# First K regrouped inside SBUF, diagonal transfers ahead of K's, one projection moved in front of the rounds, in an attention kernel on eight cores

**Profile.** The page is one execution under the profiler, slowest core; times in us unless marked ns, Lnnn a source line. Parts: engine busy times, 40 slices in busy tenths (PEclk is TensorE's granted clock), DMA queues, the critical chain, the costliest instruction groups (busy, mean ns, idle before and its releaser), DMA issues.

```text
span 210.3 us, 4060 instructions; the slowest of 8 cores (205.9 to 210.3 us)
## 1 busy us (share of the span) xinstructions
PE 158.2 (75%) x1598; PEld 130.6 (62%) x1598; DVE 122.7 (58%) x215; ACT 89.1 (42%) x149; POOL 77.8 (37%) x91
## 2 busy tenths in 40 slices
PE   7739999919997276950894299119998699798694
PEld 6635868617885156840882298019886587686693
DVE  0093376285938982922395578026999998815431
ACT  2191687214591760850183438003665567403300
POOL 7140590000280280493056008800650898490000
PEclk9966999997999666997599569856999999999969
DMA  5999964901691042179025602995410773163614
GB/s 89 300 284 342 326 225 128 224 2 50 165 205 37 23 133 47 53 156 249 19 77 102 152 3 81 199 232 130 111 53 22 177 174 121 62 122 59 224 53 150
DMA packets 26531, 28.17 MB, mean 134 GB/s; under 512 B 5296, under 2 KB 17456, under 8 KB 26512
## 3 DMA queue, kind: packets, MB, share of 16 engines
q1 hardware_dynamic: 25552, 26.33, 47.7%
q0 software_dynamic: 960, 1.57, 3.3%
HBM read 11.64 MB, written 8.39 MB: 95 GB/s over the span
## 4 chain that ended last, share of the span: by engine, by line
PE 22%; DMA 20%; SPq 18%; issue 16%; DVE 15%; ACT 5%; POOL 3%; DVEq 0%; ACTq 0%; POOLq 0%
SPq L181 8%; DMA kd<-kt 7%; PE ps_s L375 7%; SPq L177 5%; DMA kt_in<-k_scratch 5%; DVE split L628 4%; DMA vs<-in_k_aff_t 4%; DMA k_scratch<-ks 4%; PE ps_a L346 4%; PE ps_p L357 3%; SPq L173 3%; PE ps_a L357 2%; ACT ks L500 2%; DVE kt L667 2%; PE ps_p L346 2%
## 5 line engine op out<-in xcount | busy, mean ns | idle before, releaser
L831 POOL TENSOR_TENSOR weights<-ex,inv 128x512 f32<-128x512 f32 x16 | 17.0, 1061 | 87.2 <-issue 60.7
L375 PE MATMUL ps_s<-kd,kt 128*32 128x128 f32 x512 | 22.4, 347 | 28.7 <-DMA kd<-kt 28.7
L346 PE MATMUL ps_p<-split,wo 128*128 128x512 f32 (+1 forms) x168 | 36.7, 377 | 4.8 <-DVE xs L749 2.7
L375 PEld LDWEIGHTS ps_s<-kd,kt 128*32 128x32 f32 x512 | 18.8, 140 | 32.6 <-DMA kd<-kt 30.8
L346 PEld LDWEIGHTS ps_p<-split,wo 128*128 128x128 f32 x168 | 29.5, 202 | 10.4 <-DVE xs L749 3.3
L346 PE MATMUL ps_p<-split,wk 128*128 128x512 f32 x120 | 31.4, 418 | 5.5 <-ACT ks L500 5.5
L515 ACT ACTIVATE ex<-ex 128x512 f32<-128x512 f32 x16 | 10.1, 629 | 50.4 <-DVE ex L700 50.4
L346 PEld LDWEIGHTS ps_p<-split,wk 128*128 128x128 f32 x120 | 23.7, 202 | 11.7 <-ACT ks L500 6.8
L667 DVE COPY kt<-kt_in 128x512 f32<-128x512 f32 x16 | 13.0, 850 | 22.3 <-DMA kt_in<-k_scratch 22.2
L526 ACT ACTIVATE pt<-weights 32x512 f32<-32x512 f32 x32 | 20.1, 629 | 8.8 <-DVE weights L726 8.6
L693 DVE TENSOR_REDUCE mx<-ps_s 128x32 f32<-128x512 f32 x16 | 11.0, 687 | 17.5 <-PE ps_s L375 17.4
(11 more groups left out here) (60 smaller groups left out, 213.5 us busy)
## 6 DMA issues: line engine op xcount, KB each, us to landing
k_scratch<-ks SPq DMA_DIRECT2D x16, 256.0 KB, 2.6
kt_in<-k_scratch SPq DMA_DIRECT2D x16, 256.0 KB, 5.1
out<-xs SPq DMA_DIRECT2D x16, 256.0 KB, 2.6
kd<-kt SPq DMA_DIRECT2D x28, 128.0 KB, 2.5
xs<-in_x SPq DMA_DIRECT2D x3, 1024.0 KB, 17.9
oc<-ot SPq DMA_DIRECT2D x30, 64.0 KB, 2.6
oc<-ot POOLq DMA_DIRECT2D x18, 64.0 KB, 5.9
ot<-in_k_w_t SPq DMA_DIRECT2D x4, 256.0 KB, 8.3
```

The source lines that it names most:

```text
L346: last = nc.tensor.matmul(bank, w[:, a, i, P * c:P * c + P], moving, start=(i == 0 and a == d), stop=(i == C - 1 and a == 1))
L375: last = nc.tensor.matmul(ps_s[32 * pair:32 * pair + 32, q % 2, P * u:P * u + P], kt[:, tok:tok + 2, :].rearrange("p t h -> p (t h)"), kd[ ...
L831: nc.gpsimd.tensor_tensor(prob[:, r, :].rearrange("p (n j) -> p n j", j=H), ex[:, r, :].rearrange("p (n j) -> p n j", j=H), inv[:, r, :].u ...
```

**Starting point.**

| | before |
|---|---|
| time, median of 3 (lowest, highest) | 213.1 us (212.71, 213.59) |
| profiled execution, its own time | 212.06 us |
| its span on the slowest core | 210.3 us |
| TensorE busy in the span | 158.2 us, 75% |
| VectorE busy | 122.7 us, 58% |
| ScalarE busy | 89.1 us, 42% |
| GpSimd busy | 77.8 us, 37% |
| mean granted TensorE clock, medians of the dies | 0.878 and 0.844 |
| chain that ended last: TensorE, DMA, SyncE's queue | 22%, 20%, 18% |

**Task.**

```python
def modulated_linear(x, s, aff_w, aff_b, w, b):
    style = s @ aff_w.T + aff_b
    w_mod = w[None, :, :] * style[:, None, :]
    demod = jax.lax.rsqrt(jnp.sum(w_mod * w_mod, axis=2) + EPS)
    w_mod = w_mod * demod[:, :, None]
    return jnp.einsum('bni,boi->bno', x, w_mod) + b
...
kx = modulated_linear(x, s, k_aff_w, k_aff_b, k_w, k_b)
kx = kx.reshape(B, N, H, D)                       # H = 16, D = 32
q = k = v = kx
scores = jnp.einsum('bnhd,bnjd->bnhj', q, k) / math.sqrt(D)
A = jax.nn.softmax(scores, axis=-1)
out = jnp.einsum('bnhj,bnjd->bnhd', A, v).reshape(B, N, F)
return x + modulated_linear(out, s, o_aff_w, o_aff_b, o_w, o_b)
```

**Patch.**

- SyncE's program: the transfers of `diagonal` are put ahead of K's stores, loads and the regroups of the output in each round; K is stored in two halves for each batch (`keep_k(b, n)`) in place of four quarters.
- `projection(2 * C)`, the first of batch 2, runs in front of the rounds; `FILLS` names the projections of each round anew (round 3 has one). ScalarE evicts the last K projection of a round at the end of that round, not in the next.
- The first K goes from `ks` straight to `kt_in`, by ten transfers of SyncE and six of GpSimd, without HBM.
- The layouts of `k_scratch`, `ks` and `oc` become (group, chunk, position), and the last batch has a layout of its own in `ot` and `oc`, so that the regroups move runs of 2 KB (1 KB in the halves of the last batch).
- VectorE: `add_eps` of the output's factors comes before the copies of heads, `inverse_root` and the last two `weight_low` after round 0; in the tail two `finish` change places with splits.

```diff
@@ -64,8 +64,8 @@
 WARM_UPS = 9
 ROUNDS = NQ // 2
-FIRST_FILL = 2 * C
-FILLS = [[FIRST_FILL + 2 * r, FIRST_FILL + 2 * r + 1] for r in range(ROUNDS)]
+FOUR_BANKS = 2 * C
+FILLS = [[9, 10], [11, 12], [13, 14], [15], [16, 17], [18, 19], [20, 21], [22, 23]]
 SPLITS = {0: ("k", B - 1), 3: ("o", 0), 5: ("o", 1), 7: ("o", 2)}
@@ -84,7 +84,7 @@
     x_v = x.rearrange("b (c p) n -> b c p n", p=P)
     out_v = out.rearrange("b (c p) n -> b c p n", p=P)
     wk_v = k_w_t.rearrange("(c p) o -> c p o", p=P)
-    k_scratch = nc.dram_tensor("k_scratch", (B, C, P, N), F32, kind="Internal").ap()
+    k_scratch = nc.dram_tensor("k_scratch", (B, P, G, C, P), F32, kind="Internal").ap()
     with ExitStack() as ctx:
         def sb(name, shape, dtype=F32):
@@ -101,7 +101,7 @@
         xs = sb("xs", [P, B, C, N])
         split = sb("split", [P, 2, 2, C, N], F32R)
-        ks = sb("ks", [P, 2, C, N])
+        ks = sb("ks", [P, 2, G, C, P])
         kt_in = sb("kt_in", [P, H, P])
         kt = sb("kt", [P, P, H])
         kd = sb("kd", [P, G, 2 * PAIRS, BLK])
@@ -112,12 +112,14 @@
         weights = sb("weights", [P, 2, 2, 512])
         pt = sb("pt", [P, 2, G, OCT, P])
         ot = sb("ot", [P, 2, H, P])
-        oc = sb("oc", [P, C, N])
+        oc = sb("oc", [P, G, C, P])
         prob, turned = weights[:, 0, :, :], weights[:, 1, :, :]
         wk_t = ot[:, 0, :, :].rearrange("p h t -> p (h t)").rearrange("p (c f) -> p c f", c=C)
         wk_sq = ot[:, 1, :, :].rearrange("p h t -> p (h t)").rearrange("p (c f) -> p c f", c=C)
-        wo_t = oc
+        wo_t = oc[:, :, :, :].rearrange("p g c t -> p g (c t)")
+        ot_last = ot[:, (B - 1) % 2, :, :].rearrange("p h t -> p (h t)").rearrange("p (s h t) -> p s h t", s=2, h=H)
+        oc_last = oc[:, :, :, :].rearrange("p g c t -> p (g c t)").rearrange("p (s g c t) -> p s g c t", s=2, g=G, c=C)
         wo_sq = weights[:, :, :, :].rearrange("p a r f -> p (a r) f")
         aff = vs[:, :, :].rearrange("p u f -> p (u f)").rearrange("p (m k f) -> p m k f", m=2, k=SC)
...
@@ -165,21 +168,34 @@
         def half_of(tile, half):
             return by_group(tile)[:, :, HALF * half:HALF * half + HALF]
-        def k_store(eng, b, c):
-            return eng.dma_start(k_scratch[b, c], ks[:, b % 2, c, :])
+        def k_store(eng, b, n):
+            blocks = slice(2 * n, 2 * n + 2)
+            return eng.dma_start(k_scratch[b][:, :, blocks, :], ks[:, b % 2, :, blocks, :])
+        def first_kt_dma(eng, hh, g):
+            return eng.dma_start(kt_in[32 * g:32 * g + 32, HC * hh:HC * hh + HC, :], ks[32 * hh:32 * hh + 32, 0, g, :, :])
         def kt_load(eng, b, g):
-            src = k_scratch[b].rearrange("c (h d) n -> d (c h) n", d=D)
-            return eng.dma_start(kt_in[32 * g:32 * g + 32, :, :], src[:, :, P * g:P * g + P])
+            src = k_scratch[b].rearrange("(hh d) g c t -> d hh g (c t)", d=D)
+            dst = kt_in[32 * g:32 * g + 32, :, :].rearrange("p (hh c) t -> p hh (c t)", c=C)
+            return eng.dma_start(dst, src[:, :, g, :])
         def kd_dma(eng, r, g):
             rows, k = slice(32 * g, 32 * g + 32), 2 * r % Q
             return eng.dma_start(kd[rows, g, :, :].rearrange("p n f -> p (n f)"),
                                  kt[rows, QT * k:QT * k + 2 * QT, :].rearrange("p t h -> p (t h)"))
-        def oc_dma(eng, b, hh, g, t0=0, t1=P):
-            return eng.dma_start(oc[32 * hh:32 * hh + 32, :, P * g + t0:P * g + t1],
-                                 ot[32 * g:32 * g + 32, b % 2, hh:H:HC, t0:t1])
+        def oc_dma(eng, b, hh, g):
+            return eng.dma_start(oc[32 * hh:32 * hh + 32, g, :, :], ot[32 * g:32 * g + 32, b % 2, HC * hh:HC * hh + HC, :])
+        def oc_last_dma(eng, half, hh, g):
+            return eng.dma_start(oc_last[32 * hh:32 * hh + 32, half, g, :, :],
+                                 ot_last[32 * g:32 * g + 32, half, HC * hh:HC * hh + HC, :])
+        def operand(kind, b, i, half):
+            if kind == "k":
+                return xs[:, b, i, :]
+            return oc[:, :, i, :] if half is None else oc_last[:, half, :, i, :]
         block = ctx.enter_context(nc.Block())
@@ -201,16 +217,21 @@
                 for b in range(2, B):
                     sp.dma_start(xs[:, b, :, :], x_v[b].rearrange("c p n -> p c n")).then_inc(x_loaded[b], DMA)
-            def keep_k(b, c):
-                sp.wait_ge(s["proj_out"], C * b + c + 1)
-                k_store(sp, b, c).then_inc(k_stored[b], DMA)
+            def keep_k(b, n):
+                sp.wait_ge(s["proj_out"], C * b + 2 * n + 2)
+                k_store(sp, b, n).then_inc(k_stored[b], DMA)
+            def regroup_first():
+                sp.wait_ge(s["proj_out"], C)
+                for hh, g in OF_SP:
+                    first_kt_dma(sp, hh, g).then_inc(kt_landed[0], DMA)
             def regroup_k(b):
-                sp.wait_ge(k_stored[b], C * DMA)
-                if b > 0:
-                    sp.wait_ge(s["kt_ready"], Q * b)
+                sp.wait_ge(k_stored[b], 2 * DMA)
+                sp.wait_ge(s["kt_ready"], Q * b)
                 for g in range(G):
                     kt_load(sp, b, g).then_inc(kt_landed[b], DMA)
...
@@ -244,33 +265,29 @@
                 sp.dma_start(out_v[b, c], xs[:, b, c, :]).then_inc(s["stored"], DMA)
             load()
-            for c in range(C):
-                keep_k(0, c)
-            regroup_k(0)
-            for c in range(C):
-                keep_k(1, c)
+            regroup_first()
+            keep_k(1, 0)
+            keep_k(1, 1)
+            regroup_k(1)
             diagonal(1)
-            regroup_k(1)
-            for c in range(3):
-                keep_k(2, c)
+            keep_k(2, 0)
             diagonal(2)
-            keep_k(2, 3)
+            keep_k(2, 1)
+            diagonal(3)
             regroup_k(2)
-            diagonal(3)
+            regroup_out(0)
             keep_k(3, 0)
+            diagonal(4)
             keep_k(3, 1)
-            regroup_out(0)
-            keep_k(3, 2)
-            diagonal(4)
-            keep_k(3, 3)
+            diagonal(5)
             regroup_k(3)
-            diagonal(5)
             regroup_out(1)
             store(0, 0)
             diagonal(6)
-            for c in range(1, C):
-                store(0, c)
+            store(0, 1)
+            store(0, 2)
             diagonal(7)
+            store(0, 3)
             regroup_out(2)
             for c in range(C):
                 store(1, c)
...
@@ -429,6 +446,7 @@
             pe.wait_ge(s["factors_o"], 3)
             projection(C + 3)
+            projection(2 * C)
             for r in range(ROUNDS):
                 scores(2 * r)
...
@@ -494,10 +511,13 @@
                 _, b, c, _ = ITEMS[p]
                 act.wait_ge(s["proj_ps"], p + 1)
-                if b >= 2:
-                    act.wait_ge(k_stored[b - 2], C * DMA)
+                if b == 2:
+                    act.wait_ge(kt_landed[0], len(OF_SP) * DMA)
+                    act.wait_ge(first_kt_pool, len(OF_POOL) * DMA)
+                if b == 3:
+                    act.wait_ge(k_stored[1], 2 * DMA)
                 bank = ps_a if in_other_bank(p) else ps_p
-                nc.scalar.activation(ks[:, b % 2, c, :], bank[:, p % 2, :], ACT.Identity,
+                nc.scalar.activation(ks[:, b % 2, :, c, :], by_group(bank[:, p % 2, :]), ACT.Identity,
                                      bias=consts[:, BIAS_K + c:BIAS_K + c + 1],
                                      scale=demod[:, 0, c, b:b + 1]).then_inc(s["proj_out"], 1)
...
@@ -581,6 +605,7 @@
                 weight_high(wo, wo_t, i, "wo_hi")
             project_out(C + 2)
             project_out(C + 3)
+            project_out(2 * C)
             for r in range(ROUNDS):
                 q0, q1 = 2 * r, 2 * r + 1
@@ -590,8 +615,6 @@
                 exps(q1)
                 if r > 0:
                     attention_out(q1 - 2)
-                    if FILLS[r - 1][1] < FIRST_O:
-                        project_out(FILLS[r - 1][1])
                 values_out(q0)
                 values_out(q1)
                 spread(q0)
@@ -605,6 +628,9 @@
                             split_x(b, i)
                         else:
                             split_out(b, i)
+                for p in FILLS[r][1:]:
+                    if p < FIRST_O:
+                        project_out(p)
             attention_out(NQ - 2)
             attention_out(NQ - 1)
...
@@ -660,7 +686,10 @@
             def heads_together(q):
                 b, k = divmod(q, Q)
-                if k == 0:
+                if q == 0:
+                    dve.wait_ge(kt_landed[0], len(OF_SP) * DMA)
+                    dve.wait_ge(first_kt_pool, len(OF_POOL) * DMA)
+                elif k == 0:
                     dve.wait_ge(kt_landed[b], G * DMA)
                 if q >= Q:
                     dve.wait_ge(s["v_ps"], q - Q + 1)
@@ -769,24 +798,23 @@
             styles(1, ps_s[:, 1, :], "style_o_ps", "factors_o")
```

(78 more changed lines are left out.)

**Outcome.** The edit saved 16.5% of the run time.

The kernel after takes 178.19 us (177.66 to 179.87), the one before 213.2 us beside it (212.71 to 213.59). The ratio is 0.835, 95% interval 0.832 to 0.838: 35 us less. The forecast was 186.5 us with a range of 178 to 198, so the time lies barely above its lower edge. The profiled execution after took 177.66 us, with a span of 175.9 us on core 4.

What follows compares the result with a forecast made beforehand. The prediction took the order of SyncE's queue, not an engine, to bound the rounds. From 213.1 us it took 24 us in the rounds (130.7 to 107) and 2.6 us in front, giving 186.5 us, range 178 to 198.

Steps and rivals of the forecast that it cites:

- SyncE's queue bounds them: Rounds of attention: VectorE waits 7.31 us for K, TensorE 8.24 us for the diagonal's transfer, both behind K's stores in SyncE's queue.
- 76 us for eight rounds at 9.5 us: Rounds: VectorE's maxima follow each other in 9.51 us where nothing waits, so eight rounds take 76 us.
- 6.6 us for copies of heads: Rounds: copies of heads add 1.09 us in each of six rounds, 6.6 us.
- 14 us for splits: Rounds: four sets of splits add at most 3.50 us each, 14 us.
- a guessed 10 us of waits for transfers: Rounds: a guess of 10 us for waits on transfers that now run closer together.
- In front of the rounds: Before the first scores: sums end at 42.33, two projections of 3.0 us end at 48.5, against scores at 51.07; saves 2.6 us.
- K without HBM: In front of the rounds: K lands some microseconds earlier, but little is won because the variance needs sums ending at 42.33.
- Behind the rounds: The tail after the rounds keeps its issues one by one and was taken as unchanged.
- The way to a slower kernel: First K's sixteen small transfers land later, denser rounds keep transfers slow, extra projection adds 3 us: 216 us; slower, chance 0.03.

**Why the prediction was right about the gain and too cautious about its size.**

- **Main cause.** The rounds of attention shrank from 130.7 to 102.6 us because K is evicted earlier and the diagonal's transfers no longer stand behind K's. With both of these parts undone, and everything else of the change kept, the kernel took 207.7 us against 178.2 with them and 213 before: they make 29.5 of the 35 us. The rest, 5.5 us, is all that the other parts of the change are worth beside them: the first K, the stores in halves and the order of VectorE's work in front of the rounds were not undone one by one. What each of the two is worth depends on the other. The order of the queue alone undone costs 3.2 us, the plan of the projections with its own-round evictions alone undone costs 16.2 us. Read from the other end, with the early K missing the new order is worth 13.3 us (207.7 to 194.4), and with the old order in place the early K is worth 26.3 us (207.7 to 181.4).

- **What bounds the rounds.** The prediction said that SyncE's queue bounds them and no engine does, since transfers stand behind stores of K that wait for an eviction a round late. That holds for the kernel before: VectorE waited 17.4 us in the rounds for scores and 18.4 us for K; after, 0.9 and 6.2 us. What is left is VectorE's own work, as forecast: it is busy for 90.9 of 102.6 us. But the prediction named the order of the queue first and the eviction second, and the weights are the other way. Putting K's last eviction of each round back into its own round, with the new order in place and no extra projection in front, took the kernel from 194.4 to 180.9 us: 13.4 us by moving one instruction a round on ScalarE. The projection moved in front adds 2.7 us to that. With K evicted early the old order does little harm, because the load that stands ahead of the diagonal's transfers then goes out in time.

- **The rounds' time.** The sum was 76 us for eight rounds at 9.5 us, 6.6 us for copies of heads, 14 us for splits and a guessed 10 us of waits for transfers, 107 us in all. It measured 102.6 us, and that the sum came so close is in part luck, since its terms erred both ways. VectorE's timeline, added up from one round's first instruction to the next:

| part of the rounds | forecast, us | measured, us |
|---|---|---|
| VectorE's own work in eight rounds | 76 | 68.3 |
| copies of heads | 6.6 | 11.8 |
| splits | 14 | 12.2 |
| weight splitting moved into round 0 | none | 2.0 |
| waits, with 0.3 us up to the first instruction | 10 | 8.2 |

The 9.5 us were read from round 6, which has two `finish` of 0.75 us; the four rounds that fill with K alone have none and took 7.8 to 8.0 us, and only rounds 5 to 7 took 9.3 to 9.5. The 1.09 us for a pair of copies was the shortest on record: before, the six pairs took 1.15, 2.28, 1.09, 2.29, 1.09 and 2.80 us. The work moved into round 0 was passed over. The guess for the waits was the soundest term: 6.2 us for K, once 4.74 and once 1.50, and 0.9 each for scores and splits. The rounds make 4.4 of the 8.3 us by which the forecast lay too high; about 1 us lies in front of them and 2.7 behind.

- **In front of the rounds.** The forecast was 2.6 us for the variance put ahead of the copies of heads and for two projections at the full clock. The traces show 3.6 us on the slowest cores (first scores at 51.07 us, then at 47.44 us), with a projection more done by then. That the first projection would run at the full clock came true: the granted clock was 0.63 in that stretch before and 1.00 after. The steps were the ones named: the sums end at 41.51 us, the projection behind them waits 0.27 us in place of 4.29 and takes 3.01 us in place of 4.53. Of the 3.6 us, 0.8 were there before (those sums started at 41.38 us, then at 40.56). On other cores the stretch shrank by 1.8 to 7.9 us, so its size is not exact.

- **K without HBM.** That it brings little, since the copies of heads wait for the variance, is what the trace shows: the first copy starts at 41.64 us, straight after the variance at 41.55, with no wait for a transfer, where it waited 3.78 us for K before. Counted as before, 10.9 us from the last eviction (30.6 us) to the copy (41.5 us), K by way of HBM would have come at about 40.7 us after the eviction that now ends at 29.8 us, still in time. This was read from the traces; no kernel put the way through HBM back.

- **Behind the rounds.** The prediction took this stretch as unchanged and passed over the new order of VectorE's last `finish` instructions. It shrank from 28.6 to 25.9 us in the traces. The `finish` that frees a bank stood behind splits that waited for a transfer. Before, TensorE waited 1.72 us for it and its next two projections then took 4.64 us; after, it waits 0.32 us and they take 3.17. These 2.9 us cover the whole difference of the stretch. With that order alone put back the kernel took 1.6 us more by the medians and 2.4 by the ratios.

- **Runs of 2 KB.** The prediction gave them no term, rightly: with the old layouts put back the kernel took 178.0 us, with 25,379 packets in place of 16,547. The Trainium skill, page "DMA: Bandwidth & Descriptors", section "Why small descriptors are slow (HBM only)", says that transfers inside SBUF do not suffer from small descriptors. The kernel's time agrees; by the trace the regroups inside SBUF did land a little later with short pieces (3.2 us against 2.7). K's load from HBM did not (5.3 us with short pieces, 5.7 with long ones).

- **The way to a slower kernel** had the sixteen small transfers of the first K land late, denser rounds keep each transfer as slow as before, and the extra projection add 3 us in front. The copies of heads never waited for the first K. The diagonal's transfers did land a little later (2.9 us in the median against 2.5), but in the rounds K's load was the only transfer that VectorE still waited for, and the first scores came earlier in spite of the extra projection.

**What to carry to other kernels.**

When a queue issues in program order, follow each long wait back to the instruction that released the transfer in front of it, not only to the queue: here it was an eviction that stood one round late on an engine with time to spare (ScalarE was busy for 42% of the span), and moving it gave more than reordering the queue. What two cures for one wait are worth does not add (3.2 and 16.2 us alone, 29.5 together), so undo each alone and both together before giving either the credit. And where an engine's work between waits is known from a stage that runs undisturbed, the time after the cure can be summed from it, but kind of round by kind of round: here one round's 9.5 us stood for rounds that took 7.8 to 9.5.

**What the hardware showed that was not expected.**

The diagonal's four transfers land much later when K's load from HBM has just been issued ahead of them. In the kernel before they took 6.2 to 7.9 us from issue to landing in the two rounds where they came right behind such a load, and 2.3 to 2.6 us in the others. In the kernel after they took 6.5 to 6.8 us in round 1, the one place where they still stand behind the load, and 2.2 to 4.0 us in the others. With the order of the queue alone put back it was 4.6 to 5.1 and 6.5 to 6.8 us behind a load. With the late evictions put back as well it was 6.9 to 7.3 us behind a load, and 2.3 to 2.5 us in the round after batch 2's load, behind the output's regroup. So the new order shortened the transfers themselves and not only their wait in the queue. K's load of batch 2 varies too, with the same regroups of the output around it: 4.0 to 6.8 us to landing in the kernel after, 5.3 to 9.0 with late evictions, for a reason that stays open. The Trainium skill, page "DMA: Bandwidth & Descriptors", section "Issuing engines are not separate DMA queues", says that transfers of all engines run on the same 16 DMA engines and interleave. The traces are in keeping with that, but no run here took one of the neighbours away.

TensorE's clock gave back a part as well. Before, the scores of rounds 2 to 5 (64 records for both quarters of a round; the program has 16 matmuls for each quarter, not 64) took 3.61 to 3.64 us at a granted clock of 0.50 to 0.52, the lower of its two levels (1.2 GHz), against 1.95 us at 1.00 (2.4 GHz) in the other four rounds. In rounds 3 to 5 TensorE had been idle for 7.00 to 8.88 us just before. In round 2 it had been idle for only 2.85 us, but the projection ahead of that had run at 0.54, behind 5.51 us of idleness. After, two rounds are left of this: 3.21 us at a mean of 0.58, so mostly at the lower level, behind 4.08 us of idleness, and 3.64 us at 0.50 behind 5.31 us. The mean granted clock in the rounds rose from 0.86 to 0.93. What this was worth by itself was not tried.
